# The order of VectorE's split, sum and products around the chunk boundaries of a two-layer interaction kernel

### What does this kernel compute?

```python
def _cin_layer(x0, xk, W, b):
    out = jnp.einsum('bhd,bmd,shm->bsd', xk, x0, W) + b[None, :, None]
    return jax.nn.relu(out)
e = jnp.stack([tbl_0[ids[:, 0]], ..., tbl_38[ids[:, 38]]], axis=1)   # 2048 x 39 x 16
x1 = _cin_layer(e, e, W1, b1)        # 128 maps
x2 = _cin_layer(e, x1, W2, b2)       # 128 maps
z = jnp.concatenate([x1.sum(axis=-1), x2.sum(axis=-1)], axis=-1)
h = jnp.concatenate([z, dense_ctx], axis=1)
h = jnp.maximum(h @ W_top1 + b_top1, 0.0)
h = jnp.maximum(h @ W_top2 + b_top2, 0.0)
y = h @ W_top3
```

### What was edited?

`sum_x1` gets a plan entry of its own; `split_x1` moves one addition back for chunks from 5 on (k = last contraction + 2 in place of + 1), `sum_x1` to + 2 (chunks 1 to 4) or + 4 (from 5 on). The products of chunks 3 and 4 start eight fortieths of the chunk before earlier. The gathers of periods 8 to 11 are 2, 3, 3, 3 in place of 4, 3, 2, 2. At the start, the low half of w2's fourth piece is made ahead of the split of chunk 0.

```diff
 MULTIPLY_AT = [0, 4, 8, 12, 16, 20, 24]
+
+AHEAD_MULTIPLY_AT = [-8, -4, 0, 4, 8, 13, 18]
...
     if q + 1 < FIRST:
         for e in range(KT):
-            plan("multiply", NEXT_MULTIPLY_AT[e] if q == 0 else at(MULTIPLY_AT[e]), (q + 1, e))
+            plan("multiply", NEXT_MULTIPLY_AT[e] if q == 0 else at((MULTIPLY_AT if q == 1 else AHEAD_MULTIPLY_AT)[e]), (q + 1, e))
...
     plan("relu_x1", ats[-1] + 1, q + 1)
-    plan("split_x1", ats[-1] + 1, q + 1)
+
+    plan("split_x1", ats[-1] + (1 if q + 1 < FIRST else 2), q + 1)
+    plan("sum_x1", ats[-1] + (2 if q + 1 < FIRST else 4), q + 1)
...
-PER_PERIOD = [4] + [5] * 7 + [4, 3, 2, 2] * 6
+PER_PERIOD = [4] + [5] * 7 + [2, 3, 3, 3] + [4, 3, 2, 2] * 5
...
             low_w2(EARLY_PIECES)
+            for i in range(EARLY_PIECES + 1, PIECES - 1):
+                low_w2(i)
             split_x1(0)
             sum_x1(0)
-            for i in range(EARLY_PIECES + 1, PIECES - 1):
-                low_w2(i)
...
                 for i in due("split_x1", k):
                     split_x1(i)
+                for i in due("sum_x1", k):
                     sum_x1(i)
```

### What does the profiler show before the change?

The page is one execution under the profiler, slowest core; times in us unless marked ns, Lnnn a source line. Parts: engine busy times, 40 slices in busy tenths (PEclk is TensorE's granted clock), DMA queues, the critical chain, the costliest instruction groups (busy, mean ns, idle before and its releaser), DMA issues.

```text
span 334.1 us, 5005 instructions; the slowest of 8 cores (329.4 to 334.1 us)
## 1 busy us (share of the span) xinstructions
PE 313.6 (94%) x1318; PEld 234.0 (70%) x1318; DVE 286.4 (86%) x758; ACT 238.1 (71%) x844; POOL 189.8 (57%) x204
## 2 busy tenths in 40 slices
PE   8978899798999899999989998999989998999997
PEld 3655778576667577777767776777767775778765
DVE  3559998899979968999989988998899988999962
ACT  1345656778468767978878888778887888878930
POOL 6848566655655897978686886787343520111110
PEclk9999999799999999999999999999999999999997
DMA  7444324015028004100410033000500000000000
GB/s 186 116 139 85 70 37 81 5 27 154 6 59 254 19 5 131 47 4 5 117 60 6 3 81 95 4 6 22 154 2 2 0 2 0 0 2 2 0 0 0
DMA packets 14209, 16.59 MB, mean 50 GB/s; under 512 B 4057, under 2 KB 9290, under 8 KB 14181
## 3 DMA queue, kind: packets, MB, share of 16 engines
q1 hardware_dynamic: 11301, 15.59, 16.8%
q0 software_dynamic: 2880, 0.69, 3.0%
HBM read 15.00 MB, written 1.26 MB: 49 GB/s over the span
## 4 chain that ended last, share of the span: by engine, by line
PE 68%; POOL 7%; ACT 7%; DVE 6%; issue 6%; DMA 3%; SPq 2%; DVEq 0%; ACTq 0%; POOLq 0%
PE ps L890 18%; PE ps L894 17%; PE ps L891 16%; PE ps L802 9%; POOL emb L443 5%; ACT ps L579 5%; DVE lanes L692 2%; DVE lanes L680 2%; PE ps L839 2%; SPq L393 1%; DMA fac<-fields 1%; POOL pair L461 1%; PE ps L814 1%; DMA fields<-emb 1%; ACT x1h L524 1%
## 5 line engine op out<-in xcount | busy, mean ns | idle before, releaser
L579 ACT ACTIVATE ps<-ps,x 128x128 f32<-128x128 f32 x760 | 209.3, 364 | 64.4 <-PE ps L894 53.6
L890 PE MATMUL ps<-w2h,x1h 128*128 128x512 f32 (+1 forms) x320 | 146.0, 456 | 9.7 <-DVE lanes L692 6.7
L692 DVE TENSOR_TENSOR lanes<-ps,lanes 128x512 f32<-128x512 f32 x190 | 129.8, 683 | 12.0 <-ACT ps L579 6.3
L894 PE MATMUL ps<-w2h,x1l 128*128 128x512 f32 (+1 forms) x320 | 124.4, 389 | 0.9 <-DVE x1l L629 0.9
L891 PE MATMUL ps<-w2l,x1h 128*128 128x512 f32 (+1 forms) x320 | 124.0, 387 | 0.0
L443 POOL DMA_INDIRECT emb<-table,rows x90 | 94.9, 1055 | 35.2 <-issue 19.9
L680 DVE SCALAR_TENSOR_TENSOR lanes<-ps,x,lanes 128x128 f32<-128x128 f32 x360 | 101.2, 341 | 7.3 <-PE ps L894 6.7
L890 PEld LDWEIGHTS ps<-w2h,x1h 128*128 128x128 f32 x320 | 60.4, 189 | 35.0 <-DVE lanes L692 13.5
L891 PEld LDWEIGHTS ps<-w2l,x1h 128*128 128x128 f32 x320 | 60.6, 189 | 15.7 <-issue 7.7
L894 PEld LDWEIGHTS ps<-w2h,x1l 128*128 128x128 f32 x320 | 60.3, 189 | 14.1 <-DVE x1l L629 1.5
L474 POOL TENSOR_TENSOR lanes<-lanes 128x256 f32<-128x256 f32 x31 | 22.8, 734 | 81.8 <-DVE lanes L692 80.8
(11 more groups left out here) (60 smaller groups left out, 125.2 us busy)
## 6 DMA issues: line engine op xcount, KB each, us to landing
fac<-fields SPq DMA_DIRECT2D x30, 234.0 KB
w2f<-w SPq DMA_DIRECT2D x4, 512.0 KB
fac<-fields SPq DMA_DIRECT2D x15, 117.0 KB
emb<-table,rows POOLq DMA_INDIRECT x90
fields<-emb SPq DMA_DIRECT2D x18, 53.6 KB
wt1s<-wt SPq DMA_DIRECT2D x1, 512.0 KB
wt2s<-wt SPq DMA_DIRECT2D x1, 512.0 KB
flat<-fields SPq DMA_DIRECT2D x6, 78.0 KB
```

The costliest lines, as they stand in the source:

```text
L579: act.activation(lane, lane, ACT.Copy, scale=x0[:, t, m:m + 1]).then_inc(scaled, 1)
L692: dve.tensor_tensor(own, bank(s), own, ALU.add).then_inc(added, 1)
L890: pe.matmul(dst, hi, w2h[:, w], start=True, stop=False)
L894: pe.matmul(dst, lo, w2h[:, w], start=False, stop=True).then_inc(bank_full, 1)
```

### What were the times without the change?

| | before |
|---|---|
| median of 3 runs (lowest, highest) | 338.27 us (336.34, 339.91) |
| the profiled execution: time, span | 335.87 us, 334.1 us |
| TensorE busy | 313.6 us, 94% |
| VectorE busy | 286.4 us, 86% |
| ScalarE busy | 238.1 us, 71% |
| GpSimd busy | 189.8 us, 57% |
| granted TensorE clock, mean of each core | 0.984 to 1.0 |

### Did it help?

The edit cost 2.8% of the run time.

| | before | after |
|---|---|---|
| median (lowest, highest) of 4 runs each | 339.09 us (336.34, 341.54) | 347.86 us (345.80, 351.88) |
| ratio, 95% interval | | 1.0278 (1.0224 to 1.0333) |
| the profiled execution: time, span | 335.87 us, 334.1 us | 347.56 us, 345.8 us |
| spans of the eight cores | 329.4 to 334.1 us | 334.9 to 345.8 us |
| mean granted TensorE clock of the cores | 0.984 to 1.0 | 0.955 to 0.99 |

The kernel became 2.8% slower, 9.4 us. The ratios, and the differences worked out from them, go by fast executions alone, those in which no die of four cores ran longer than the other at a lower clock, so they differ a little from differences of the medians (8.8 us here). VectorE's work is the same to 0.6 us; TensorE executes as many matmuls (1318) and is busy 10 us longer.

The account below looks back on a forecast made before the run. TensorE, busy 94% of the span, sets the pace, so only its waits can move. The terms -3.2 + 3.0 + 2.1 - 1.2 make +0.7 us: 339.2 us, range 334.5 to 342.5 us.

Parts of the forecast that it names:

- where the wait comes and how long it is: Next chunk's first contraction waits for the sum over d, which ends at 173.4 against a start at 172.78: 0.7 us each.
- the term of +2.1 us for three boundaries: At three chunk boundaries the first contraction waits for the late sum over d, 0.7 us each, +2.1 us.
- the term of -1.2 us at the last boundary: No contraction follows the last boundary, so TensorE's wait for a wide addition goes there: -1.2 us.
- the 3.2 us gained early: Earlier products of chunks 3 and 4 save 1.5 us, two fewer gathers ahead of GpSimd's low pair 1.7 us.
- chunk 6's first contraction eats that gain: Behind chunk 5's x1, the later split and sum start the contraction about 3 us late, +3.0 us, eating the 3.2 us.
- The sum of the terms: Whole kernel: -3.2 + 3.0 + 2.1 - 1.2 = +0.7 us, giving 339.2 us.
- The way to the other side: Sum done before TensorE's contraction: five boundaries give 1.2 us each, 3.2 us stay, 329 us; faster by over 1%: 0.24.

### Why was the prediction right about the wait and wrong about its price?

The prediction forecast 339.2 us with a range of 334.5 to 342.5 us and no clear change; the kernel took 347.9 us, 2.8% more.

**The main cause.** The sum over d of a chunk's x1 is made two additions behind the split instead of right behind it. It reads the PSUM bank X1 that the next chunk's first contraction overwrites, and now ends 1.88 us after TensorE is ready for it. TensorE stands still, and its granted clock then falls from 1.00 to half, 1.2 GHz, for a stretch that costs 1.6 to 1.7 us more. With the sum alone put back behind the split the kernel went from 1.0278 to 0.9967 of the time before; with nothing but the late sum added to the kernel before, the time rose by about 11.5 us, from 338.1 us to 349.4 and 349.8 us. With the wait kept but filled with matmuls whose result is thrown away, and chunk 6's wait filled likewise, the ratio was 1.0058: of 9.4 us, 7.5 us were the clock behind these four waits and about 2 us the rest.

**Right: where the wait comes and how long it is.** The prediction said that the first contraction of the next chunk would wait for the sum and start 0.7 us later than before at each of three boundaries, with an older wait of 1.2 us already taken off. Measured where the clock stayed up: 36.28 us from contraction to contraction against 35.56 us, so 0.72 us. With the clock held by the filled waits the whole kernel took 340.2 us, within the range.

**Wrong: the term of +2.1 us for three boundaries.** This is the step that failed most. It priced the wait and nothing behind it. The slowest core needed 37.87 and 37.91 us a chunk in place of 35.56, that is 2.3 us a boundary, of which 1.6 us come from the half clock. The same was missing at the boundary ahead of them, where the clock added 2.7 us to the next chunk (39.00 us against 36.28). The kernel before had a hint. Its clock did not fall behind the 1.17 us waits at the later boundaries, but in the profiled core it fell behind 62 us, where waits of 1.05 and 1.26 us stood close together, and in two other cores it fell behind a wait of 1.8 us for the low pair, 1.7 us of clock each time. The prediction did not name the clock at all.

The Trainium skill, TensorE: Matmul & The Clock Gate, section "What's actually happening", says that "the default state is throttled, and activity releases the throttle". The traces agree: the clock fell behind waits of TensorE and came back, and with two or three throwaway matmuls in each of the four waits it did not fall behind any of them. The same page's table of the two states gives 1.2 and 2.4 GHz; here the same matmuls start every 0.43 us at the lower and every 0.23 us at the higher level.

**Wrong: the term of -1.2 us at the last boundary.** The prediction counted the wait for a wide addition there as gone. It was 1.17 us before and 1.10 us after: the late sum stands ahead of the next wide addition, and TensorE now waits for that one. With the sum right behind the split 0.7 us were left.

**Right: the 3.2 us gained early.** The parts were products of chunks 3 and 4 earlier (1.5 us) and two gathers fewer ahead of the low pair (1.7 us). In the median over the cores chunk 5's first contraction came at 106.2 us instead of 107.9 us, 1.7 us sooner, and TensorE was ready for chunk 6's at 131.5 us instead of 135.3 us, 3.8 us sooner; in the slowest cores that last gain was 2.7 us. The wait for the low pair, 1.7 us, was gone.

**Right in size, wrong in the cause: chunk 6's first contraction eats that gain.** The prediction named the late sum (3.0 us) and left the gathers that the change moves to later periods to the range. The contraction waited 3.0 to 4.1 us in seven cores for a product of GpSimd whose fields came late, and 2.6 us for the sum in one. So the size was met partly by luck. With only the old gathers put back the sum was what it waited for, 2.6 us, and the time did not fall (1.0309). With the sum near its split the late gathers cost about 2.3 us (0.9967 against 0.9899), so they are a real cost, hidden here behind the other.

**The sum of the terms.** It was +0.7 us, which on 338.27 us makes 339.0 us and not 339.2 us; that changes nothing.

**The way to the other side.** The prediction named 329 us for the case that the sum is done in time: 1.2 us at each of five boundaries, and the early gain stays. With the sum near the split and the old gathers the kernel took 0.9899 of the time before, 3.4 us faster, a little over a third of that. The trace of the kernel before has the 1.17 us wait at four boundaries and not at five, at 172.0, 207.5, 243.1 and 278.7 us. Of it, 1.0 us a chunk came back, and at the last boundary 0.5 us. The early gain did not stay either: with the old gathers the wait for the low pair was back (1.9 us), and chunk 6's first contraction still waited 0.9 us for the sum.

### What carries over to other kernels?

When an instruction is moved back to fill an idle gap, look for who overwrites what it reads: here VectorE's idle time ahead of the split went from 1.31 to 0.71 us, and TensorE's bank came free 1.9 us late. Price a new wait of TensorE with the granted clock behind it, from stretches of the trace where the clock did fall; here that was more than twice the net delay. And when two late inputs meet at one instruction, undoing one of them may show nothing: undo both, and each by itself.

### What did the runs show of the hardware?

A wait of 1.88 us in an otherwise busy stretch was followed by the half clock in 19 of 24 cases, one of 1.17 us in none at the same places. The length of one wait does not decide it alone. In the kernel before, the waits of 1.7 to 1.9 us for the low pair were followed by a fall in only two of eight cores; two shorter waits close together, of 1.05 and 1.26 us in one core and of 0.8 and 1.0 us in two others, came with one too; and core 2 of the changed kernel waited 3.2 us at chunk 6 without a fall. Which of the waits it hits differs by core in one execution: core 2 lost 1.7 us of clock between 36 and 290 us and ended after 334.9 us, core 7 lost 8.5 us there, and 3.4 us more between 24 and 32 us, and ended after 345.8 us, with the same three waits. As the time is that of the slowest of eight cores, the core with the most falls sets it. And work that yields nothing can pay: two throwaway matmuls in each of the three waits and three in the fourth took 7.5 us off the changed kernel; with four and six, running 1.4 us over, they took off almost nothing.
